# Five GpSimd additions and copies split into tiles, the residual addition moved to GpSimd, and the step orders rewritten, in a two-layer decoder on one core

## The chip, the core and the metric

One NeuronCore of a Trainium2 chip runs the whole program. The metric is the device time of one execution in microseconds (us); lower is better. Engines are named as in the profile: PE (matrix engine; PEld its weight loads), DVE (vector engine), ACT (scalar engine), POOL (GpSimd), SP (the queue that issues the DMAs). Each runs its own instruction list in order, and they meet only at semaphores.

## What is computed

128 sequences of 64 tokens, 128 features each, go through two layers with three sublayers each; each sublayer reads a layer norm of the running x and is added to x. This is cut to what bears on the change:

```python
x = x + mamba2_with_mlp(layernorm(x))            # layer 0, the "mixer"; its own MLP has bias b2
x = x + windowed_cross_attention(layernorm(x), ctx)
x = x + ternary_ffn(layernorm(x))                # bias fb2
x = x + attention_conv_attention(layernorm(x))   # layer 1, output bias ob
x = x + cross_attention(layernorm(x), ctx, mask)
x = x + top2_of_8_experts(layernorm(x))
```

## The kernel before

The batch is worked through in 16 groups of 8 sequences. A group is 4 tiles (T = 4) of 128 tokens; a tensor of a group is 128 partitions x 4 x 128 = 512 columns. Three chains of work treat a group one after the other: chain A (layer 0), chain B (the two attentions of layer 1), chain C (cross attention, experts, output). They are interleaved: while the loop body does A of group i, it does B of group i-1 and C of group i-2. Group 0's chain A runs alone, then comes a "fill" (A of 1 with B of 0), a loop of 14 passes, a "drain" (B of 15 with C of 14), and C of 15 alone.

Each chain is a generator that yields at named steps (A00 to A32, B00 to B16, C0 to C2, B20 to B26, E00 to E05, X0 to X8). A step of one name can have pieces on several engines. `ORDER` holds, for each engine and for fill, loop and drain, a string of letters: each letter lets that chain issue its next piece. So the strings alone decide what stands behind what in an engine's list.

The steps that matter here:

- A00: DVE takes the statistics of `xin`; POOL raises variances to the power -0.5 (`rsqrt`, L527), result `rs`.
- A02: DVE writes `h` from `xin` and `rs` (L759, four tile instructions), PE transposes each tile of `h` (L1482). A03: DVE writes `u` (L763); POOL writes `xb = xin + b2m` (L538, one instruction of 512 columns).
- A13: DVE writes `x1` (four tiles, each counts up `x1_ready`) and its statistics; POOL the rsqrt. A14: DVE adds `xb = xb + x1` (L853, 512 columns), then writes `h` from `x1` (L856); PE transposes `h`. A16: DVE adds the MLP's product to `xb`, giving `xA`.
- A17: statistics of `xA`. A27, A28: the same again; DVE writes `h` (L956), from it the quantised `xq`, which PE transposes (L1615). POOL writes `xb = xA + fb2` (L582). A31: PE transposes four tiles of the quantised activations (L1631), ACT copies each out of PSUM, PE multiplies it (L1637). A32: DVE writes `xB`.
- B00, B01: statistics of `xB`, rsqrt `frs` on POOL, DVE writes `fh` (L1011), PE transposes it (L1646). B02, B03: queries and keys, their low halves on DVE (L733). B04: PE scores, DVE row maxima, and on POOL `xo = xB + ob` (L593). B05 (POOL): `ctxTB`, a copy of `ctxT` as a multiplication by ones (L600). B16 (B06): PE weighs the values (L1743).
- C1: DVE adds `xo` and the projected attention into `xC` (L1087). E00, E01: statistics, `bh`, and on POOL `acc = xC + bh` (L612). X0 to X7: the experts; piece one of step Xe is the up product of expert e+1, piece two the down product of expert e (L1876).

SP loads `xin` of a later group once `u` and POOL's `xb` (L538) of the group in it are done.

## Time and profile before

| | |
|---|---|
| runs | 2642.4, 2650.04, 2656.5 us; median 2650.04 |
| profiled execution | 2648.69 us; its span from the first to the last instruction is 2646.6 us |
| busy share of the span | PE 83%, PEld 62%, DVE 72%, ACT 43%, POOL 16% |
| one pass of the loop | about 150.6 us (the first rsqrt of B00 starts at 1052.95, 1203.73 and 1353.53 us) |
| mean granted PE clock | 0.881 of full speed (full is 2.4 GHz, half is 1.2 GHz) |

A row of stretches gives, for each engine, the busy time and the count of instructions in it, then the granted clock of PE. A row of groups gives line, engine, operation, names and shapes, count, then the busy time in us and the mean ns of one, then the idle time of the engine just before them and what ended it. A row of the timeline gives start and length in us.

### The profile page before, as it was taken

What the parts mean: (1) busy time and instruction counts of PE and PEld (TensorE: products, weight loads), DVE (VectorE), ACT (ScalarE), POOL (GpSimd) and SP (SyncE); (2) the same over time, 40 slices, a digit from 0 to 9 for tenths busy, and PEclk for the clock granted to TensorE, in tenths of its full rate; (3) what the DMA queues carried; (4) which work ended last, traced back from release to release, by engine and by line L of the source; (5) the groups of instructions that cost most, each with busy time, mean ns of one, the idle gap of its engine ahead of it and who ended that gap; (6) DMA issues with size and microseconds to landing.
All of it is one profiled execution on the core that took longest, in us unless ns stands there. A gap on an engine that the chain in (4) does not pass through costs nothing.

```text
span 2646.6 us, 76547 instructions
## 1 busy us (share of the span) xinstructions
PE 2209.2 (83%) x30410; PEld 1637.9 (62%) x30410; DVE 1917.4 (72%) x6077; ACT 1141.3 (43%) x2019; POOL 412.9 (16%) x706
## 2 busy tenths in 40 slices
PE   2557788988988888988988898898888898898867
PEld 1335566766666666666666676666666666666655
DVE  4464778787777878787777878777787878777444
ACT  0242544545354443544454454535444354444221
POOL 2121202112111111112120211211111111210000
PEclk9777789898989988898998989898998889898677
DMA  4000000000000000000000000000000000000000
GB/s 107 7 5 7 1 14 6 10 10 2 14 7 14 6 14 6 8 8 6 14 6 14 6 10 10 2 14 7 14 6 14 6 8 8 6 4 6 4 5 5
DMA packets 64090, 27.95 MB, mean 11 GB/s; under 512 B 32600, under 2 KB 62624, under 8 KB 63728
## 3 DMA queue, kind: packets, MB, share of 16 engines
q1 hardware_dynamic: 57120, 20.88, 3.1%
q8 instruction: 266, 4.36, 0.7%
q10 hardware_dynamic: 6608, 1.92, 0.3%
q14 instruction: 96, 0.79, 0.1%
HBM read 18.60 MB, written 4.19 MB: 9 GB/s over the span
## 4 chain that ended last, share of the span: by engine, by line
issue 62%; PE 15%; POOL 10%; DVE 8%; ACT 3%; SPq 1%; POOLq 0%; DMA 0%; DVEq 0%; ACTq 0%
POOL prod L574 2%; POOL rs L527 2%; PE PB L1652 2%; PE PC L1876 2%; POOL room_seg L560 1%; DVE bh L1079 1%; POOL dp L548 1%; POOL dp L552 1%; PE PB L1743 1%; PE PA L1482 1%; DVE h L759 1%; POOL ctxTB L600 1%; POOL acc L612 1%; POOL xb L582 1%; SPq L455 1%
## 5 line engine op out<-in xcount | busy, mean ns | idle before, releaser
L1876 PE MATMUL PC<-mw,room_hidden 128*128 128x128 f32 x2048 | 260.9, 281 | 1.4 <-DVE acc L1205 1.3
L1876 PEld LDWEIGHTS PC<-mw,room_hidden 128*128 128x128 f32 x2048 | 241.4, 193 | 11.7 <-issue 6.0
L1031 DVE TENSOR_REDUCE nmx<-PB 128x16 f32<-128x1024 f32 x128 | 156.5, 1223 | 72.1 <-PE PB L1688 71.6
L1357 ACT ACTIVATE room_turn<-PB 128x512 f32<-128x512 f32 x256 | 138.9, 595 | 118.3 <-PE PB L1711 117.5
L1743 PEld LDWEIGHTS PB<-Vx,room_turn 128*64 128x64 f32 x4096 | 145.4, 151 | 69.1 <-ACT room_turn L1357 42.9
L1205 DVE SCALAR_TENSOR_TENSOR acc<-PC,cwt,acc 128x128 f32<-128x128 f32 x512 | 143.8, 344 | 50.1 <-PE PC L1876 49.4
L1743 PE MATMUL PB<-Vx,room_turn 128*64 128x18 f32 x4096 | 158.2, 222 | 23.2 <-ACT room_turn L1357 23.2
L527 POOL TENSOR_TENSOR rs<-var,mhalf 128x8 f32<-128x8 f32 (+1 forms) x64 | 75.5, 1179 | 577.3 <-DVE var L867 347.2
L1414 ACT ACTIVATE room_hidden<-PC,mb 128x512 f32<-128x512 f32 x128 | 87.7, 685 | 113.0 <-PE PC L1850 112.3
L1353 ACT ACTIVATE shift<-PB 16x256 bf16<-16x256 bf16 x128 | 47.9, 374 | 201.9 <-PE PB L1694 201.4
L1701 PE MATMUL PB<-shift,pick 80*128 80x256 bf16 x512 | 81.4, 283 | 51.8 <-ACT shift L1353 51.8
L1688 PEld LDWEIGHTS PB<-room_keys 32*64 32x64 f16 x4096 | 70.1, 108 | 76.6 <-issue 57.6
L1395 ACT ACTIVATE room_prob<-room_prob 128x512 f32<-128x512 f32 x128 | 77.7, 630 | 90.1 <-DVE room_prob L1113 90.1
L1848 PE MATMUL PC<-bhh,mw1h 128*128 128x512 f16 x256 | 103.2, 403 | 5.6 <-ACT room_hidden L1414 5.6
L1192 DVE TENSOR_SCALAR room_hidden<-PC,mb 128x512 f32<-128x512 f32 x128 | 95.6, 747 | 15.2 <-PE PC L1850 15.2
L1235 ACT ACTIVATE room_cturn<-PC 128x512 f32<-128x512 f32 x128 | 69.8, 592 | 83.6 <-PE PC L1816 83.5
L574 POOL TENSOR_TENSOR prod<-O,sc 128x192 f32<-128x192 f32 x128 | 60.4, 509 | 282.6 <-DVE sc L935 282.6
L1849 PE MATMUL PC<-bhl,mw1h 128*128 128x512 f16 x256 | 103.1, 403 | 0.0
L1688 PE MATMUL PB<-room_keys 32*64 32x64 f16 x4096 | 99.1, 200 | 4.6
L1850 PE MATMUL PC<-bhh,mw1l 128*128 128x512 f16 x256 | 102.9, 402 | 0.0
L1711 PE MATMUL PB<-room_keys 32*64 32x64 f16 x4096 | 96.7, 199 | 4.6
L1816 PE MATMUL PC<-ident,room_prob 128*128 128x128 f32 x512 | 91.3, 328 | 10.7 <-DVE room_prob L1104 9.0
(363 smaller groups left out, 5323.7 us busy)
## 6 DMA issues: line engine op xcount, KB each, us to landing
xin<-in_x_dram SPq DMA_DIRECT2D x16, 256.0 KB, 3.2
ctxn<-in_ctx_dram SPq DMA_DIRECT2D x16, 256.0 KB, 2.8
out_dram<-acc SPq DMA_DIRECT2D x16, 256.0 KB, 3.8
idsb<-in_itok_BxS_dram SPq DMA_DIRECT2D x32, 64.0 KB, 2.7
maskE<-in_mask_Bx1xSxS_ff_dram SPq DMA_DIRECT2D x16, 128.0 KB, 3.3
room_seg<-in_L_ffn_W_dram SPq DMA_DIRECT2D x1, 1024.0 KB, 8.1
w_in<-in_L_attn_W_in_dram SPq DMA_DIRECT2D x1, 274.0 KB, 2.8
w1m<-in_L_attn_mlp_w_dram ACTq DMA_DIRECT2D x1, 256.0 KB, 5.3
```

What stands on the lines that cost most here:

```text
L527: pool.tensor_tensor(dst, src, mhalf[:, 0:k], ALU.pow).then_inc(sig(done), 1)
L574: pool.tensor_tensor(prod[:, x_, t, :, :], O[:, t, :, :], sc[:, x_, t, :].unsqueeze(2).broadcast_to([P, 3, S]), ALU.mult).then_inc(sig("OW ...
L1031: v.tensor_reduce(nmx[:, t % 2, :], PB[:, :, :].rearrange("p k (a s) -> p (k a) s", s=S), AX.X, ALU.max, negate=True).then_inc(sig("shift_ ...
L1205: ins = v.scalar_tensor_tensor(acc[:, t, :], PC[:, 2, t * P:t * P + P], cwt[:, t, e - 1:e], acc[:, t, :], ALU.mult, ALU.add)
L1357: act.activation(PT[:, t % 2, q, :, :].rearrange("p a s -> p (a s)"), PB[:, q, :], ACT.Exp).then_inc(sig("PT_ready"), 1)
L1688: ins = mm(PB[S * b:S * b + S, j % 2, at:at + S], augT[rows_, t, 0, c_, S * b:S * b + S], augT[rows_, t, 1, c_, S * b:S * b + S], start=Fa ...
L1711: ins = mm(PB[S * h2:S * h2 + S, j % 2, at:at + S], augT[rows_, t, 1, 2 * cc + h2, S * b:S * b + S], augT[rows_, t, 0, 2 * cc + h2, S * b: ...
L1743: ins = mm(dst[S * b:S * b + S, VW * a_:VW * a_ + VW], src[:, t % 2, j % 2, 2 * (j // 2) + cc, S * b:S * b + S], vals[:, 2 * t + b, a_, :] ...
L1848: mm(PC[:, c_, :], hi, bhh[:, :], start=True, stop=False)
L1849: mm(PC[:, c_, :], hi, bhl[:, :], start=False, stop=False)
L1850: mm(PC[:, c_, :], lo, bhh[:, :], start=False, stop=True).then_inc(sig("w1_ps"), 1)
L1876: ins = mm(PC[:, 2, tile(t)], hid[:, e % 2, c_, tile(t)], mw2[:, 2 * e + c_, :], start=(c_ == 0), stop=(c_ == 1))
```

## The change

1. Five POOL instructions of 512 columns (L538 `xb`, L582 `xb`, L593 `xo`, L600 `ctxTB`, L612 `acc`) become four of 128 columns each. Each counts up its semaphore, so all waits on `xb_ready`, `xb2_ready`, `xo_ready`, `ctxTB_ready` and `xh_ready` now count four for a group. `xo` waits for each tile of `xB` instead of for all four. Every reader still waits for all four tiles.
2. The addition `xb = xb + x1` (L853) leaves DVE. POOL does it in a new step A14 as four tile instructions, each after a wait on its `xb` and `x1` tile. DVE's step A16 waits for all four.
3. All twelve order strings are rewritten.

```diff
-                pool.tensor_tensor(xb[:, :, :], xin[:, :, :], b2m[:, :].unsqueeze(1).broadcast_to([P, T, D]),
-                                   ALU.add).then_inc(sig("xb_ready"), 1)
+                for t in range(T):
+                    pool.tensor_tensor(xb[:, t, :], xin[:, t, :], b2m[:, :], ALU.add).then_inc(sig("xb_ready"), 1)
...
+                yield "A14"
+                for t in range(T):
+                    pool.wait_ge(sig("xb_ready"), i * T + t + 1)
+                    pool.wait_ge(sig("x1_ready"), i * 5 + t + 1)
+                    pool.tensor_tensor(xb[:, t, :], xb[:, t, :], x1[:, t, :], ALU.add).then_inc(sig("xb_sum"), 1)
                 yield "A17"
...
-                pool.wait_ge(sig("xB_part"), i * 4 + 4)
-                pool.tensor_tensor(xo[:, :, :], xB[:, :, :], ob[:, :].unsqueeze(1).broadcast_to([P, T, D]),
-                                   ALU.add).then_inc(sig("xo_ready"), 1)
+                for t in range(T):
+                    pool.wait_ge(sig("xB_part"), i * T + t + 1)
+                    pool.tensor_tensor(xo[:, t, :], xB[:, t, :], ob[:, :], ALU.add).then_inc(sig("xo_ready"), 1)
...
                 yield "A14"
-                v.wait_ge(sig("xb_ready"), i + 1)
-                v.tensor_tensor(xb[:, :, :], xb[:, :, :], x1[:, :, :], ALU.add).then_inc(sig("xb_sum"), 1)
                 v.wait_ge(sig("ln_rstd"), i * 4 + 2)
...
                 yield "A16"
-                v.wait_ge(sig("xb_sum"), i + 1)
+                v.wait_ge(sig("xb_sum"), i * T + T)
```

`ctxTB`, `acc` and the second `xb` are split in the same way. With the letters of the loop's strings replaced by the steps that they issue, the orders differ in these places (what is not shown is the same or moved by a step or two):

```
POOL before  B00 A00 A03 B20 B04 A07 A08 A12 B05 A13 A17 E00 E01 A23 A27 A28
POOL after   B00 A00 A03 B20 A07 A08 B04 A12 A13 A14 A17 B05 E00 E01 A23 A27 A28

DVE before   B00 A00 C1 B01 A02 A03 B20 B02 B02 B03 A05 B21 A06 ...
DVE after    B00 A00 B01 C1 A02 B02 B20 A03 A05 B02 B03 B21 A06 ...

PE before    ... A12 B25 B04 B26 B24 B05 B05 A14 B25 A15 B06 B26 B24 B04 A15 A15 B05 B05 ...
PE after     ... A12 B25 B04 B26 B24 B05 A14 B05 A15 B25 B06 B26 B04 A15 A15 B24 B05 B05 ...

PE before    ... B15 X5 B15 X5 B16 A31 X6 A31 A31 X6 X7 A31 A31 A31 A31 A31 X7
PE after     ... B15 B15 X5 X6 B16 X6 X7 A31 A31 A31 A31 A31 A31 A31 A31 X7
```

ACT's sequence has the same function changes, and so the same six table loads in a pass, before and after.

## Rows read from the trace of the kernel before

**Rows 1.** The page's first part, busy time of each engine.
```profile
PE 2209.2 (83%) x30410; PEld 1637.9 (62%) x30410; DVE 1917.4 (72%) x6077; ACT 1141.3 (43%) x2019; POOL 412.9 (16%) x706
```
**Rows 2.** Stretch of one loop pass (1204 to 1355 us).
```profile
1204.00:1355.00 151.00, 132.45 (x1901) 99.11 (x1900) 119.30 (x385) 70.96 (x126) 26.05 (x44) 0.92 0.04 9
```
**Rows 3.** Stretches inside the pass from 1204, read for PE's busy time and clock.
```profile
1204.00:1212.00 8.00, 5.29 (x17) 3.79 (x17) 7.76 (x34) 1.19 (x2) 4.16 (x4) 0.50 0.00 1
1239.00:1242.00 3.00, 2.01 (x68) 1.23 (x60) 2.84 (x7) 0.67 (x2) 0.00 (x0) 1.00 0.02 5
1243.00:1253.00 10.00, 9.46 (x67) 9.26 (x68) 7.91 (x17) 3.67 (x6) 2.15 (x2) 0.50 0.01 2
1260.00:1263.00 3.00, 2.65 (x10) 1.73 (x9) 2.88 (x5) 1.49 (x4) 0.00 (x0) 0.50 0.00 0
```
**Rows 4.** Groups of instructions on POOL, whole run.
```profile
L538 POOL TENSOR_TENSOR xb<-xin,b2m 128x512 f32<-128x512 f32 x16 | 20.2, 1261 | 0.0
L574 POOL TENSOR_TENSOR prod<-O,sc 128x192 f32<-128x192 f32 x128 | 60.4, 509 | 282.6 <-DVE sc L935 282.6
L552 POOL TENSOR_TENSOR dp<-dp,dq 128x16 f32<-128x16 f32 x112 | 25.1, 224 | 8.8
```
**Rows 5.** Groups of instructions on DVE, whole run.
```profile
L853 DVE TENSOR_TENSOR xb<-xb,x 128x512 f32<-128x512 f32 x16 | 11.0, 684 | 0.0
L856 DVE TENSOR_SCALAR h<-x,rs 128x128 f32<-128x128 f32 x64 | 13.9, 282 | 1.8 <-POOL rs L527 1.8
L759 DVE TENSOR_SCALAR h<-xin,mv,rs 128x128 f32<-128x128 f32 x64 | 31.8, 558 | 3.6 <-POOL rs L527 2.6
L763 DVE TENSOR_SCALAR u<-xin,mv,rs 128x128 f32<-128x128 f32 x64 | 17.8, 342 | 0.0
L956 DVE TENSOR_SCALAR h<-xA,mv,rs 128x128 f32<-128x128 f32 x64 | 32.8, 572 | 1.9 <-POOL rs L527 1.8
```
**Rows 6.** Timeline of POOL, then the chain, at step A02 (1206 to 1209 us).
```profile
1206.83 1.26 POOL L538 TENSOR_TENSOR xb<-xin,b2m 128x512 f32<-128x512 f32 x1
...
1206.97 1.12 issue
1208.09 0.85 DVE h L759 x3
```
**Rows 7.** Timeline of POOL, DVE and PE around step A14.
```profile
1255.68 1.01 POOL L527 TENSOR_TENSOR rs<-var,mhalf 128x4 f32<-128x4 f32 x1 [2.57 <-DVE var L850]
...
1257.11 0.69 DVE L853 TENSOR_TENSOR xb<-xb,x 128x512 f32<-128x512 f32 x1
1257.71 0.87 DVE L856 TENSOR_SCALAR h<-x,rs 128x128 f32<-128x128 f32 x4
...
1259.24 0.66 PE L1482 MATMUL PA<-ident,h 128*128 128x128 f32 x4
...
1261.04 1.11 PE L1816 MATMUL PC<-ident,room_prob 128*128 128x128 f32 x4 [0.35 <-DVE room_prob L1104]
```
**Rows 8.** Timeline of DVE in group 0, while POOL runs a row of instructions.
```profile
128.96 0.71 DVE L940 TENSOR_TENSOR Pm<-prod 128x256 f32<-128x256 f32 x1 [2.01 <-POOL prod L574]
131.00 0.42 DVE L940 TENSOR_TENSOR Pm<-prod 128x256 f32<-128x256 f32 x1 [1.33 <-POOL prod L574]
```
**Rows 9.** Timeline of DVE and PE at the ends of a loop pass.
```profile
1205.10 0.69 DVE L1087 TENSOR_TENSOR xC<-xo,PC 128x512 f32<-128x512 f32 x1
1206.18 1.17 PE L1646 MATMUL PB<-ident,fh 128*128 128x128 f32 x4 [1.84 <-DVE fh L1011]
1208.22 1.25 PE L1482 MATMUL PA<-ident,h 128*128 128x128 f32 x4 [0.88 <-DVE h L759]
...
1340.51 1.11 PE L1743 MATMUL PB<-Vx,room_turn 128*64 128x18 f32 x32 [0.79 <-ACT room_turn L1357]
```
**Rows 10.** Timeline of POOL, two rsqrts that stand behind moved or new work.
```profile
1278.57 1.01 POOL L527 TENSOR_TENSOR rs<-var,mhalf 128x4 f32<-128x4 f32 x1 [21.89 <-DVE var L867]
1289.58 1.01 POOL L527 TENSOR_TENSOR brs<-bvar,mhalf 128x4 f32<-128x4 f32 x1 [10.00 <-DVE bvar L1075]
```

More of the change, by code:

```diff
@@ L44 @@
 ORDER = {
-    "pool": "BAACBAAABAACCAAA",
-    "vector": ("BACBAACBBBACAAABACBCAAAABABCACBCCAABACCCBCBCCAABCACABBBCCBCBCCCBACBAACCCBACBCAACABCCBAAACC"
-               "AAAAACACABAACCAC"),
-    "scalar": ("CBABAAAACBABBAACABBCACCBBACCABBACCCBBACCAAABABCCCBBCBABBABBCABACBCACBACABCACBBCACACBAAABAA"
-               "ACAA"),
-    "tensor": ("CCBABBABACAABCBBCBCAABBCCABACBABBCBACBCCBBACABCCBAABBACBCCBCBCCABBABBBCACBBCBACBCACBBCCBCB"
-               "ACABCCBCBABAACACABCBCBACAACCAAAAAC"),
-    "fill_pool": "BAAABBAAAAAAA",
-    "fill_vector": "BABAABBABAABAABAAABAABABABAABBABAABABBBBAABABAAABABAAAAAAAAAAABBAAB",
-    "fill_scalar": "BABAABAABBAABBAAABBAABBABBAAAAABBBBAABBBBBAAAABBABBAABAAAABAAAABBA",
-    "fill_tensor": ("BBABABAABABBBBABAABABABBBBABBABABAABBABABBABBABBBAABBBBBBAABBAAABAABBBAAAAABAABAB"),
-    "drain_pool": "BCCBBC",
-    "drain_vector": "BBCCBCBBBCCBCCCBCBCCBCBCCCBBCCBCCBBCBCBCCBCCCCBCBCCCBCCBCCBCBCCCB",
-    "drain_scalar": "CBBBCBBCBCBCCCCBBCCCBBCCBBCCBCBCBCBBBCBBBCCCCBBCBCBCBCBCBB",
-    "drain_tensor": ("CCBBBCBBCCBCBBCCBCBCBCBCCBBBBCCBCBBCBCCBBCBCBCBCCBBCBBBCCCCBCBCBCBCBCBCBCBCBCBCBCBCCBBCB"),
+    "pool": "BAACAABAAAABCCAAA",
+    "vector": ("BABCABCAABBCAAABACBAAACABABCACCBCAABACCCBCBCCABACACABBBCCBCBCCCBABCCAACCBABCACACACCBACABCA"
+               "AAAACACBAAAACCAC"),
+    "scalar": ("CBABAAABAACBBACABABABCCCBCACABBACCCBABCCAAABACBCCBCBAABBBBBCAABCBCCABACABCACCBBAACACBAABAC"
+               "AAAA"),
+    "tensor": ("CCBABABBAABCACBBCBAABCBACCBACBABBCBACBCCBABACBCBAACBBCABCCBCBCCAABBBBBCACBBCBAACBCCBCBCBCB"
+               "CAACBCBCBCAABACACABBCCBCCAAAAAAAAC"),
+    "fill_pool": "BAAAAAABABAAAA",
+    "fill_vector": "BBAAABABBAABAABAAAAABABAABABBBABAABBBABBABABAABAABABABAAAAAAAAAABAA",
+    "fill_scalar": "BABAABABABABBAAAABBAAABBBABAABAABBBBBABABBAABAABABBABBAAABAABAAAAA",
+    "fill_tensor": ("BBAABBBAAABBBABABAABABABBBBBABBABABABABBBBBAABBBABAABBBBBBAABBBBAABAABABBAAAAAAAA"),
+    "drain_pool": "BCBBCC",
+    "drain_vector": "BCBCCBBBBCCBBCBCCBCBCCCBBCCCBBBBCBCCCBCCCBCCBCCCBCCBCCCCBCBCCCCBC",
+    "drain_scalar": "CBBCBBBCCBCBCCBCBBBCCCBBCCBBCCBCBBBBBCBBCBCCCCBBCCCBBCCBCB",
+    "drain_tensor": ("CCBBCBBBCCBCBBCCBBCBBCBBBCBCCBBCBBCBCBCBCBCBBBCBBCCBBCBCBCCBCCCBCBCBCBCCBCBCBCBCCBCBCBCC"),
 }
@@ L581, in chain_a @@
                 pool.wait_ge(sig("x2_ready"), i + 1)
-                pool.tensor_tensor(xb[:, :, :], xA[:, :, :], fb2[:, :].unsqueeze(1).broadcast_to([P, T, D]),
-                                   ALU.add).then_inc(sig("xb2_ready"), 1)
+                for t in range(T):
+                    pool.tensor_tensor(xb[:, t, :], xA[:, t, :], fb2[:, :], ALU.add).then_inc(sig("xb2_ready"), 1)
             def chain_b(i):
@@ L591, in chain_b @@
                     pool.wait_ge(sig("xC_sum"), i * 2 - 1)
-                pool.wait_ge(sig("xB_part"), i * 4 + 4)
-                pool.tensor_tensor(xo[:, :, :], xB[:, :, :], ob[:, :].unsqueeze(1).broadcast_to([P, T, D]),
-                                   ALU.add).then_inc(sig("xo_ready"), 1)
+                for t in range(T):
+                    pool.wait_ge(sig("xB_part"), i * T + t + 1)
+                    pool.tensor_tensor(xo[:, t, :], xB[:, t, :], ob[:, :], ALU.add).then_inc(sig("xo_ready"), 1)
                 yield "B05"
@@ L599, in chain_b @@
                 pool.wait_ge(sig("ctxT_ready"), i + 1)
-                pool.tensor_tensor(ctxTB[:, :, :], ctxT[:, :, :], ones[:, :].unsqueeze(1).broadcast_to([P, T, P]),
-                                   ALU.mult).then_inc(sig("ctxTB_ready"), 1)
+                for t in range(T):
+                    pool.tensor_tensor(ctxTB[:, t, :], ctxT[:, t, :], ones[:, :], ALU.mult).then_inc(sig("ctxTB_ready"), 1)
             def chain_c(i):
@@ L611, in chain_c @@
                     pool.wait_ge(sig("stored"), i * 16)
-                pool.tensor_tensor(acc[:, :, :], xC[:, :, :], bh[:, :, :], ALU.add).then_inc(sig("xh_ready"), 1)
+                for t in range(T):
+                    pool.tensor_tensor(acc[:, t, :], xC[:, t, :], bh[:, t, :], ALU.add).then_inc(sig("xh_ready"), 1)
             alone(chain_a(0))
@@ L1082, in chain_c @@
                 yield "C1"
-                v.wait_ge(sig("xo_ready"), i + 1)
+                v.wait_ge(sig("xo_ready"), i * T + T)
                 if not first(i):
-                    v.wait_ge(sig("xh_ready"), i)
+                    v.wait_ge(sig("xh_ready"), i * T)
                 v.wait_ge(sig("o_ps"), i * 2 + 1)
@@ L1186, in chain_c @@
                     if e == 0:
-                        v.wait_ge(sig("xh_ready"), i + 1)
+                        v.wait_ge(sig("xh_ready"), i * T + T)
                     if e < E:
```

10 lines of the change are left out of this document (5 added, 5 removed).

## The prediction

> **What bounds the kernel now.** The page's busy shares come first [rows 1]: PE leads with 83% of the span and DVE follows with 72%; POOL, which gets the new work, has 16%. Shares over the span mix the loop with fill and drain, so the second view is the stretch of one pass of the loop [rows 2]: of 151 us PE is busy 132.45, DVE 119.30, POOL 26.05. PE is short of full by some 18 us a pass, and the kernel is bound by PE's work plus PE's waits. Fourteen passes at about 150.6 us are 2108 us of the 2646.6; fill, drain and the chains that run alone are the other 538. A microsecond a pass is therefore 14 us, 0.5% of the run.
>
> The third view is PE's clock inside the pass [rows 3]. It is granted at 0.50, the 1.2 GHz level, from 1204 to 1212, from 1243 to 1253 and from 1260 to 1263; in between it is at 1.00. Before the second fall PE had been busy 2.01 of 3 us (1239 to 1242). The price of a slow stretch can be read at the same four transposes: 1.25 us at half clock [rows 9], 0.66 at full [rows 7], a factor of 1.9.
>
> The last view is PE's waits one by one. Those that the change touches are at the two ends of a pass: 1.84 us for `fh`, 0.88 us for the `h` of A02, 0.79 us for ACT's `room_turn` before B16 [rows 9], and 0.35 us for DVE's `room_prob` shortly after A14 [rows 7].
>
> **Part 1: five POOL instructions in four pieces each.** A 512-column instruction takes 1.261 us, a 192-column one 0.509, a 16-column one 0.224 [rows 4]. No row has 128 columns. On the line from 16 to 192 columns it is 0.224 + 112 x 0.00162 = 0.41 us, on the line from 16 to 512 it is 0.224 + 112 x 0.00209 = 0.46. I take 0.42, the side of the nearer row. Four pieces are 1.68 us (1.63 to 1.83) in place of 1.26: +0.42 us at each of five places, 2.1 us of POOL a group. POOL waits before every one of the rsqrts that follow, so this is hidden: 21.89 us before the rsqrt of A17 and 10.00 before that of E00 [rows 10]; without that cover each place would put 0.42 us on the chain. SP's queue waits on POOL's A03 and on `u`; its load of `xin` leaves later, because `u` moves behind B02 and B20, but it is wanted a whole pass later, and the loads behind it in that queue wait for later steps anyhow.
>
> What the pieces do to DVE matters more. At A02 POOL's `xb` runs from 1206.83 for 1.26 us; DVE's first `h` stops for 1.12 us and goes on at 1208.09, the instant POOL is done [rows 6]. So the four `h` cost 4 x 0.558 = 2.23 us of busy time, where the four `u`, the same form without company, cost 4 x 0.342 = 1.37 [rows 5]: 0.86 lost. The same loss stands at A28 in L956, 4 x (0.572 - 0.342) = 0.92 us, with POOL's other `xb`. In elapsed time the set of A02 takes 2.05 us (1206.90 to 1208.94); alone it would take 0.85 x 4/3 = 1.13 [rows 6].
>
> In pieces, DVE can start after one piece. What comes then depends on who is served next. If DVE keeps going, a set ends after 0.42 + 1.13 = 1.55 us: a gain of 0.5. If the engines take turns strictly, all four pieces stand between the tiles: 1.68 + 1.13 = 2.81, a loss of 0.8. One row speaks to this: within a row of 192-column POOL instructions a DVE addition took 0.71 us where its twin, 2 us later, took 0.42, so it waited for one and got in ahead of the next [rows 8]; it was alone, and says nothing of four in a row. A piece of 16 columns costs 0.224 us [rows 4], so about half of a piece's 0.42 us is start-up, in which a DVE tile may well fit. I take the middle: 2.05 as now, no gain and no loss, at both places (-0.5 to +0.8 each).
>
> **Part 2: the residual addition.** DVE loses 0.684 us a group [rows 5]. POOL gains 4 x 0.42 = 1.68 us, on two SBUF inputs. The place decides: POOL's order is A13, A14, so the pieces start when the rsqrt ends, at 1255.68 + 1.01 = 1256.69, and last until about 1258.4. DVE's row maximum of B04 ends at 1257.1, and then come the four `h` of the same step, 0.87 us, today undisturbed [rows 7]. From now on they share that time with the pieces, three of which are still to come: 0 to 3 x 0.42 = 1.26 us. By the loss of one tile behind one POOL instruction I take 0.9. DVE's sum at this place is -0.68 + 0.9 = +0.2 us (-0.68 to +0.58). Behind the waiting A14 on POOL stands only the rsqrt of A17, 20 us later [rows 10], and DVE's wait on `xb_sum` in A16 comes only once the MLP's products are done. PE's transposes of these `h`, at 1259.24 today, stand one B05 piece earlier in the new order, so a late `h` makes PE wait where it did not.
>
> The Trainium skill speaks against this part. Its page "SBUF — State Buffer", section "Who interferes with whom", says that a DVE instruction in a two-port mode or with two SBUF inputs and a reading POOL instruction exclude each other for a whole instruction. By that rule, the trace agrees, with the 1.12 us stop. Carried to strict turns at all three places it gives 0.8 + 0.8 + 0.58 - 0.6 (the orders, below) = +1.6 us a pass, that is 2673 us; this is the far end of the first rival.
>
> **Part 3: the orders.** At the start of a pass DVE now writes `fh` ahead of `xC` (L1087). Today `xC` starts at 1205.10 and `fh` 0.61 us later, and PE waits for `fh` [rows 9], so B01 comes 0.6 us earlier. But PE next waits for `h` of A02, which hangs on POOL's rsqrt and not on DVE. I take half: -0.3 (-0.6 to 0). DVE then waits for PE's B02 where it used to write `u`; PE has its own list full there, so I cost this at nothing; without that cover it is the length of `u`, 1.37 us [rows 5]. At the end of a pass the up product of expert 7 moves ahead of B16 and covers the 0.79 us wait [rows 9]. In exchange the eight pieces of A31 stand together, and the hand-over from transpose to ACT copy to product has nothing beside it: one PSUM hand-over is of the size of the 0.35 to 0.88 us waits of [rows 7, 9], I take 0.5, between none and two of them (1.0). Net -0.3 (-0.8 to +0.2). POOL's `xo` leaves the neighbourhood of B03 for that of A10, whose tiles wait for ACT anyhow, and `ctxTB` moves to A18: nothing.
>
> **The sum.** 0 + 0 + 0.2 - 0.3 - 0.3 = -0.4 us a pass, -6 us in 14 passes. In fill, drain and the lone chains the same collisions come with less PE work over them: +1 us for the lot. The profiled execution took 2648.69 us, 2.1 more than its span, and stands 1.35 under the median of 2650.04. 2650 - 5 = 2645 us.
>
> **The rivals.**
>
> *The moved addition slows the step that it was to relieve (slower).* The three remaining pieces alternate with `h`, PE's transposes come 0.6 us late, PE idles before them, and it does so right before the slow stretch that starts at 1260, which PE's thin work can lengthen. If that stretch grows by 3 us, work at a factor of 1.9 costs 1.4 us more. Together 2.0 us a pass, 28 in all: 2678 us. It decides once `h` (L856) is complete more than about 1 us after DVE reaches it. For it speaks the full stop [rows 6]; against it that PE has independent steps behind A14.
>
> *Pieces let DVE through (faster).* DVE waits for one piece and then keeps the port. A02 and A28 gain 0.5 us each, A14 0.68 - 0.42 = 0.26, and the start of the pass its full 0.6. That is 1.9 us a pass, 26 in all: 2624 us. For it speaks the one addition that got in [rows 8]; against it that it needed no second entry.
>
> *The orders cost more than the additions.* The A31 block exposes its hand-over at both ends, 1.0 us, and the 0.79 only moves into it: with the other terms 1.0 + 0.2 - 0.3 = +0.9 us a pass, 14 with the fill, 2664 us. For it speaks that PE already waits 0.79 us on ACT there [rows 9]; against it that the down product of expert 6 now stands ahead of the block, while the activations are still being made.
>
> **How the numbers follow.** A measurement of this kernel tells about 0.5% (13 us) from no change. The forecast, 2645 us with its own spread of 2632 to 2660, gets 0.42, of which 0.05 falls under 2637 and counts as faster. The faster rival gets 0.26, the slower one 0.22, the orders 0.10, half of it beyond 0.5%. So faster is 0.26 + 0.05 = 0.31, slower 0.22 + 0.05 = 0.27, and the rest, 0.42, is the same. The outer ends of all terms are -0.5 - 0.5 - 0.68 - 0.6 - 0.8 = -3.1 and 0.8 + 0.8 + 0.58 + 0 + 0.2 = +2.4 us a pass, 2607 and 2685 us with the fill; they leave no more than 2 in 10 outside, since the slow stretch can add to the upper one. I give 2608 to 2686.
>
> **What the profile after would show.** POOL's pieces at 0.41 to 0.46 us, POOL's busy time up by 16 x 3.8 = 61 us to about 474. The groups L759 and L956 with means near 0.34 us or near 0.56: whether DVE still stops. L856 above its 0.282. PE's wait for `fh` shorter by 0.6, and the 0.79 before B16 gone. The slow stretches still three in a pass and of the same length. The prediction is wrong if a stretch of half clock appears or vanishes (one of 10 us is worth up to 10 - 10/1.9 = 4.7 us a pass), or if the pass changes by more than 2 us through waits of which none is named here.

## The result and the profile after

The change made the kernel slower. Its four runs took 2716.94 to 2772.49 us, median 2740.16; four runs of the kernel before, on the same chip, took 2642.4 to 2656.5, median 2652.04. The ratio is 1.031, with a 95% interval of 1.020 to 1.042; ratios, here and below, leave out runs more than 1.5% above the fastest of their kernel, here the 2772.49. The forecast was 2645 us, range 2608 to 2686: the time lies outside it. The kernel is also less steady than before: its runs spread over 2%, at mean granted clocks from 0.863 down to 0.847.

The profiled execution took 2716.94 us, at the fast end. First the page of the kernel after, busy times, span and PE's granted clock in 40 slices; these lines answer to [rows 1]:

```profile
span 2715.1 us, 76969 instructions
...
PE 2275.9 (84%) x30410; PEld 1672.7 (62%) x30410; DVE 1917.1 (71%) x6061; ACT 1150.3 (42%) x2019; POOL 481.5 (18%) x1010
...
PEclk9777779888898988899898989889898989889687
```

PE has the same 30410 instructions as before and is busy 66.7 us longer (2275.9 against 2209.2). The span grew by 68.5 us. So nearly all that was lost is PE doing the same work more slowly, and almost nothing is new waiting. The mean granted clock, 0.881 before and 0.863 after, gives the size: 0.119 x 2 x 2646.6 = 630 us at half clock before and 0.137 x 2 x 2715.1 = 744 after, 114 us more. At the prediction's factor of 1.9 these are worth 114 - 114/1.9 = 54 of the 68.5 us, an estimate. DVE's busy time did not change at all (1917.1 against 1917.4), though 16 additions left it, and POOL's rose by 69 us.

Where in the run? The first POOL rsqrt of a pass, `frs`, marks its start. Before, the 14 distances between them are 148.6 to 153.2 us. After, they are, in order, 160.3, 160.4, 160.4, 160.4, 160.8, 155.1, 150.5, 150.2, 150.2, 155.0, 155.5, 150.5, 154.7 and 158.4. They sum to 2182.4 against 2115.6, +66.8; the first distance, the fill, adds 5.9, and the rest of the run gives 4.2 back. Passes of one program, with the same instructions and no branch between them, come in three lengths, about 150, 155 and 160 us (the last one takes 158.4).

Next, stretches of the kernel after as in [rows 2] (per engine busy time and count, then the granted clock): one slow pass, one fast pass.

```profile
621.00:782.00 161.00, 142.14 (x1902) 104.32 (x1900) 118.96 (x377) 71.85 (x126) 29.99 (x63) 0.87 0.03 9
1409.00:1559.00 150.00, 132.85 (x1899) 99.28 (x1899) 117.77 (x373) 71.30 (x126) 29.50 (x63) 0.92 0.04 9
```

The fast pass is that of [rows 2]: 132.85 us of PE at 0.92. The slow one has 9.3 us more PE busy time for the same work, at 0.87, and that is most of the 10.2 us by which it is longer (160.4 against 150.2). The stretches of half clock within them, which answer to [rows 3]; five of the slow pass, then two of the three of the fast one:

```profile
625.00:635.00 10.00, 10.00 (x24) 6.21 (x24) 5.83 (x23) 3.84 (x6) 2.13 (x4) 0.50 0.00 1
662.00:672.00 10.00, 9.21 (x93) 8.77 (x94) 8.90 (x18) 4.70 (x8) 0.91 (x1) 0.51 0.01 2
679.00:686.00 7.00, 6.96 (x50) 4.11 (x49) 4.16 (x8) 3.34 (x6) 0.00 (x0) 0.52 0.01 2
713.00:720.00 7.00, 6.43 (x48) 3.24 (x46) 3.25 (x8) 2.34 (x5) 1.69 (x4) 0.53 0.01 4
724.00:731.00 7.00, 7.00 (x95) 6.00 (x95) 4.36 (x17) 0.17 (x1) 0.00 (x0) 0.53 0.01 2
...
1407.00:1417.00 10.00, 7.76 (x26) 5.71 (x26) 7.41 (x35) 1.83 (x4) 4.34 (x6) 0.52 0.01 2
1464.00:1468.00 4.00, 3.99 (x40) 2.03 (x38) 3.78 (x7) 2.34 (x5) 0.00 (x0) 0.57 0.02 4
```

In the fast pass they last 10, 10 and 4 us, counted from 2 us before `frs`: the picture of before. In the slow pass the third lasts 7 (679 to 686, around the steps A14 and A15), two new ones follow at 713 and 724, directly behind the last piece of B13 (steps B14 to A21), and the first one of a pass that follows such a pass begins 3 to 4 us after `frs` (621.27) instead of 2 us before. That is 41 us at 1.2 GHz instead of 24. Work at half clock is slower by the factor 1.9 of the prediction, so 17 us more of it are worth 17 - 17/1.9 = 8 us. The kernel before has a light form of the same thing: in its four passes of 153.1 to 153.2 us the clock is also at half from 94 to 97 and from 128 to 131 us behind `frs`.

How the changed parts themselves came out is seen on POOL and DVE, in the timeline of the pass that starts at 1102.87; these lines answer to [rows 4, 6, 7]:

```profile
1106.00 1.69 POOL L539 TENSOR_TENSOR xb<-xin,b2m 128x128 f32<-128x128 f32 x4
1159.72 1.69 POOL L571 TENSOR_TENSOR xb<-xb,x 128x128 f32<-128x128 f32 x4
...
1106.07 1.71 DVE L765 TENSOR_SCALAR h<-xin,mv,rs 128x128 f32<-128x128 f32 x4 [0.16 <-POOL rs L527]
1159.87 0.33 DVE L1041 CAST shs<-nmx 128x16 bf16<-128x16 f32 x1
1160.24 0.38 DVE L1043 TENSOR_TENSOR shs<-nmx,shs 128x16 bf16<-128x16 f32 x1
1160.55 1.34 DVE L860 TENSOR_SCALAR h<-x,rs 128x128 f32<-128x128 f32 x4
```

Four pieces take 1.69 us, 0.42 each. At A02 DVE starts 0.07 us behind POOL, and its four tiles take 1.71 us: as long as the pieces, neither held up by more than a piece. At A14 it is `shs` of B04 that meets the first pieces (0.33 and 0.38 us), and `h` takes 1.34 us where it took 0.87 [rows 7]. The groups of the whole run, which answer to [rows 5]:

```profile
L882 DVE TENSOR_TENSOR O<-pf,iota 128x192 f32<-128x192 f32 x64 | 29.6, 522 | 0.5
L765 DVE TENSOR_SCALAR h<-xin,mv,rs 128x128 f32<-128x128 f32 x64 | 27.3, 486 | 5.9 <-POOL rs L527 5.9
L960 DVE TENSOR_SCALAR h<-xA,mv,rs 128x128 f32<-128x128 f32 x64 | 27.1, 482 | 1.3 <-POOL rs L527 1.1
L860 DVE TENSOR_SCALAR h<-x,rs 128x128 f32<-128x128 f32 x64 | 22.3, 407 | 1.1 <-POOL rs L527 1.1
```

The 11 us that the 16 additions took [rows 5] are spent again: `h` of A14 costs 8.4 us more (22.3 against 13.9), and the comparisons `O`, which now run while POOL copies `ctxTB` at A18, take 522 ns where they took 353 before, 11 us more in all. The `h` of A02 and A28 give 10 us back. And at the start and the end of a pass, on PE, what answers to [rows 9]:

```profile
1104.67 1.02 PE L1650 MATMUL PB<-ident,fh 128*128 128x128 f32 x4 [2.46 <-DVE fh L1015]
1106.59 1.72 PE L1486 MATMUL PA<-ident,h 128*128 128x128 f32 x4 [0.90 <-DVE h L765]
...
1245.77 1.11 PE L1747 MATMUL PB<-Vx,room_turn 128*64 128x18 f32 x32
...
1249.60 0.40 PE L1641 MATMUL PA<-f2T,room_chan 128*128 128x128 bf16 x4 [0.25 <-ACT room_chan L1239]
```

Both ends improved. PE transposes `fh` 1.80 us after `frs` starts (1104.67 - 1102.87) where it was 2.45 (1206.18 - 1203.73), and `h` of A02 after 3.72 where it was 4.49. The wait of 0.79 us before B16 is gone, and the block of eight A31 pieces shows one wait of 0.25. So every change of which the prediction made a cost was small, and three of them were good (the pieces' meeting with `h`, the start, the end). The loss is in the clock.

### The profile page after: what moved, and what is told of

Its sections match the earlier page's. It is cut to its first block, busy times and chain, and to the rows that moved or that the text cites. A ratio compares the mean times of both kernels' runs of the same rounds, so it can differ in the third digit from the quotient of the medians.

```text
span 2715.1 us, 76969 instructions
## 1 busy us (share of the span) xinstructions
PE 2275.9 (84%) x30410; PEld 1672.7 (62%) x30410; DVE 1917.1 (71%) x6061; ACT 1150.3 (42%) x2019; POOL 481.5 (18%) x1010
## 4 chain that ended last, share of the span: by engine, by line
issue 60%; PE 18%; POOL 12%; DVE 7%; ACT 2%; SPq 1%; POOLq 1%; DMA 0%; DVEq 0%; ACTq 0%
POOL prod L579 2%; PE PB L1656 2%; PE PC L1880 2%; POOL rs L527 1%; PE PA L1486 1%; POOL ctxTB L606 1%; DVE bh L1083 1%; PE PB L1747 1%; POOL dp L548 1%; POOL room_seg L560 1%; PE PA L1496 1%; POOL dp L552 1%; POOL xb L588 1%; DVE Vx L752 1%; POOL xb L571 1%
## 5 line engine op out<-in xcount | busy, mean ns | idle before, releaser
L1747 PEld LDWEIGHTS PB<-Vx,room_turn 128*64 128x64 f32 x4096 | 153.6, 158 | 55.3 <-ACT room_turn L1361 34.6
L1747 PE MATMUL PB<-Vx,room_turn 128*64 128x18 f32 x4096 | 166.8, 227 | 20.1 <-ACT room_turn L1361 20.1
L1692 PEld LDWEIGHTS PB<-room_keys 32*64 32x64 f16 x4096 | 71.0, 110 | 80.4 <-issue 61.2
L1239 ACT ACTIVATE bhT<-PC 128x512 f32<-128x512 f32 x64 | 38.2, 597 | 192.8 <-PE PC L1460 140.9
L1715 PEld LDWEIGHTS PB<-room_keys 32*64 32x64 f16 x4096 | 70.5, 112 | 50.3 <-issue 30.9
```

Source lines behind the costliest of these rows:

```text
L1239: act.activation(dst, src, ACT.Copy).then_inc(sig(done), 1)
L1692: ins = mm(PB[S * b:S * b + S, j % 2, at:at + S], augT[rows_, t, 0, c_, S * b:S * b + S], augT[rows_, t, 1, c_, S * b:S * b + S], start=Fa ...
L1715: ins = mm(PB[S * h2:S * h2 + S, j % 2, at:at + S], augT[rows_, t, 1, 2 * cc + h2, S * b:S * b + S], augT[rows_, t, 0, 2 * cc + h2, S * b: ...
L1747: ins = mm(dst[S * b:S * b + S, VW * a_:VW * a_ + VW], src[:, t % 2, j % 2, 2 * (j // 2) + cc, S * b:S * b + S], vals[:, 2 * t + b, a_, :] ...
```

## The experiments

Three parts can be told apart: the new instructions (split and moved addition), the orders of the three big engines, and the place of single steps. Runs of one batch shared a chip and its runs of the kernel before; ratios are against those. Where an edit takes a part of an order string, it is written with the letters' positions: positions up to 24, 31 and 41 (DVE, ACT, PE) are the **start** of a pass, up to 65, 61 and 78 its **middle** (with the steps around A14 and A15 up to 50, 48 and 60, and the steps from C2 on, with B13, behind them), and the rest its **tail**.

### Batch 1: instructions or orders

**The new instructions under the old orders.** POOL's strings of before get one A for the step A14, behind A13.

```diff
 ORDER = {                      # on top of the changed kernel
-    "pool": "BAACAABAAAABCCAAA",
+    "pool": "BAACBAAABAAACCAAA",
...                             # fill_pool likewise, the ten other strings as before
```

> The split instructions and the moved addition with the order strings of the kernel before (one letter added for the new step A14, right behind A13). Theory O (the rewritten orders are what costs, because they thin out PE's work near the cross attention's end, and PE's clock falls there in extra stretches of a pass): 2640 to 2665 us, passes of 150 to 153 us, half-clock stretches as before (10, 10 and 3 to 4 us). Rival P (the pieces and the moved addition cost by themselves, through the turns that DVE and POOL take): about 2700 us or more, passes of 155 to 160 us.

Measured: 2635.62 us (2633.67 to 2635.8), ratio 0.991 (0.989 to 0.993), faster. PE is back at 2208.5 us. Passes are 147.0 to 151.7 us. The instructions are not the cause; they are a gain.

```profile
PE 2208.5 (84%) x30410; PEld 1637.4 (62%) x30410; DVE 1911.0 (73%) x6061; ACT 1142.2 (43%) x2019; POOL 475.9 (18%) x1010
...
1352.00:1501.00 149.00, 132.29 (x1898) 99.11 (x1899) 117.25 (x372) 70.97 (x126) 28.80 (x62) 0.92 0.04 9
```

**The new orders with the old instructions.** POOL's strings of after lose the letter of A14; everything else of the code is that of before.

```diff
-    "pool": "BAACBAAABAACCAAA",   # on top of the kernel before
+    "pool": "BAACAABAAABCCAAA",
...                                # the eleven other strings as after
```

> The new order strings with the instructions of the kernel before (512-column POOL instructions, the addition on DVE in A14; the letter of POOL's A14 taken out). Theory O: 2700 us or more, passes of 155 to 160 us with extra half-clock stretches some 90 to 110 us into the pass. Rival P: within 0.5% of the kernel before.

Measured: 2699.02 us (2690.91 to 2706.55), ratio 1.014 (1.011 to 1.017). The orders alone make the kernel slower, with one pass of 163.9 us. A stretch of that pass has what the slow passes of the changed kernel have, more PE busy time at a lower clock:

```profile
773.00:936.00 163.00, 144.33 (x1899) 106.23 (x1899) 118.11 (x370) 71.85 (x126) 24.62 (x43) 0.85 0.03 8
```

**The changed kernel with POOL's copy `ctxTB` back at its old place,** ahead of A13 instead of beside A18.

```diff
-    "pool": "BAACAABAAAABCCAAA",
+    "pool": "BAACAABABAAACCAAA",
```

> The changed kernel with one letter of POOL's loop string moved: the copy ctxTB stands behind the rsqrt pair before A13 again (as in the kernel before), not beside DVE's one-hot comparisons of A18. Theory C (the copy beside A18 slows DVE by 0.8 us there, the comparisons take 1.95 us in place of 1.17, and this is what thins PE's work enough for the clock to fall some 90 us into the pass): 2640 to 2670 us, the comparisons back at 353 ns each, the new 0.41 us wait of PE for ccx gone. Rival (the thin place comes from other parts of the orders): 2700 us or more in spite of the undisturbed comparisons.

Measured: 2655.35 us, but 2639.03 to 2686.71 over ten runs; ratio 0.998 (0.995 to 1.001), without the two highest. In its profiled execution, one of these two (2684.01 us), the first six passes of the loop take 156.9 to 157.4 us, the seventh 154.7, and the others 148.2 to 150.3. With everything else new, the copy's old place takes away nearly the whole loss of the median, but slow passes remain in some runs.

### Batch 2: single steps put back

**The copy beside A18, with the old orders elsewhere:** the new instructions of batch 1, and on POOL alone the copy moved to where the change puts it.

```diff
-    "pool": "BAACBAAABAAACCAAA",
+    "pool": "BAACBAAAAAABCCAAA",
```

> The split instructions and the moved addition with the old orders (the kernel that took 2636 us), but with one letter of POOL's loop string moved: the copy ctxTB stands behind the rsqrt of A17, beside DVE's comparisons of A18, as in the changed kernel. Theory C (this place alone makes PE's clock fall about 90 us into a pass): 2670 us or more, most passes with an extra half-clock stretch there, 154 us and more. Rival (the copy's place costs only where the rest of the new orders has thinned PE's work already): 2630 to 2650 us, the comparisons at 520 ns instead of 354 and no more.

Measured: 2635.6 us (2634.11 to 2638.64, ten runs), ratio 0.996 (0.994 to 0.998), passes of 148.2 to 151.5. By itself the copy's new place costs nothing by the times (2635.62 without it), and at most 0.5% by the ratios (0.991 without it), which are from two chips. It slows `O` to 452 ns, 6.6 us of DVE time, and not to the 522 ns of the changed kernel.

**Copy back, and PE's and ACT's orders from C2 to B13 back,** directly ahead of the new half-clock stretches.

```diff
-    "pool": "BAACAABAAAABCCAAA",
+    "pool": "BAACAABABAAACCAAA",
...
-    "scalar": AFTER,
-    "tensor": AFTER,
+    "scalar": AFTER[:48] + BEFORE[48:61] + AFTER[61:],
+    "tensor": AFTER[:60] + BEFORE[60:78] + AFTER[78:],
```

> The changed kernel with the copy put back and, besides, PE's and ACT's letters from C2 to B13 in the old order (A18 B13 B13 A19 on PE, B12 C2 B13 A18 B13 B12 A19 on ACT). Theory R (the order there is the second half of the cause: ACT's second split of B12 comes late and PE idles before the last B13 pieces): the passes of 157 us go, all loop passes 149 to 152 us, 2610 to 2640 us. Rival F (a pass with the extra stretch hands the state on to the next, whatever stands there, and fill sets it): passes of 157 us remain, 2640 to 2690 us.

Measured: 2717.91 us (2689.91 to 2731.29), ratio 1.022 (1.015 to 1.028): worse than with the copy back alone. The new order at the place where the clock falls is not what makes it fall.

**The changed kernel with the old orders of the fill.**

```diff
-    "fill_tensor": AFTER,
+    "fill_tensor": BEFORE,       # and fill_pool, fill_vector, fill_scalar
```

> The changed kernel with the four fill strings of the kernel before, loop and drain as changed. Rival F (fill sets the state that the loop then keeps): no passes of 160 us from the start, 2680 us or less. Theory R: the passes of 160 and 155 us come as in the changed kernel, 2700 us or more.

Measured: one run, 2676.94 us. The fill takes 135.6 us instead of 139.8, and the loop begins with another mix of passes, 150.3 to 160.5 us. This is 40 us under the lowest run of the changed kernel, so the fill may bear on how many slow passes there are, as far as one run can tell; slow passes come all the same.

**The split alone,** the addition on DVE as before, all orders old.

```diff
-                yield "A14"
-                for t in range(T):
...
-                    pool.tensor_tensor(xb[:, t, :], xb[:, t, :], x1[:, t, :], ALU.add).then_inc(sig("xb_sum"), 1)
...
+                v.wait_ge(sig("xb_ready"), i * T + T)
+                v.tensor_tensor(xb[:, :, :], xb[:, :, :], x1[:, :, :], ALU.add).then_inc(sig("xb_sum"), 1)
```

> Old orders and the five split instructions alone; the addition stays on DVE in one instruction of 512 columns. Theory S (the gain of 0.9% of split and move together comes from the split, which lets DVE's h of A02 and A28 through 0.3 us sooner): 2630 to 2645 us. Rival (it comes from the addition's leaving DVE): no change against the kernel before, 2645 to 2660 us.

Measured: 2631.1 us (2629.2 to 2631.82), ratio 0.994 (0.990 to 0.997). The means of `h` at A02 and A28:

```profile
L757 DVE TENSOR_SCALAR h<-xin,mv,rs 128x128 f32<-128x128 f32 x64 | 25.5, 457 | 3.6 <-POOL rs L524 2.6
L954 DVE TENSOR_SCALAR h<-xA,mv,rs 128x128 f32<-128x128 f32 x64 | 27.4, 486 | 1.9 <-POOL rs L524 1.8
```

A group gains 4 x (0.558 - 0.457) + 4 x (0.572 - 0.486) = 0.75 us of DVE time by it, 12 us in 16 groups. If all of it reaches the time, it is most of the 16 us between the medians (2647.4 and 2631.1). The moved addition, on the same chip, is the 4.5 us from here to the 2635.6 above, with the copy's place in between: if anything it costs.

### Batch 3: start, middle and tail

On top of the new instructions under the old orders (0.991 in batch 1), each part of the three strings is made new by itself, then two together. The edit of the first:

```diff
-    "vector": BEFORE,
-    "scalar": BEFORE,
-    "tensor": BEFORE,
+    "vector": AFTER[:24] + BEFORE[24:],
+    "scalar": AFTER[:31] + BEFORE[31:],
+    "tensor": AFTER[:41] + BEFORE[41:],
```

**Start new.**

> The split instructions and the moved addition, with the old strings for POOL, fill and drain; of the loop's strings for DVE, ACT and PE only the first part, B00 to A10 or so, is the new one. The healthy base of this took 2636 us with loop passes of 149 to 152 us. Theory T (the extra half-clock stretches come from the end of the pass, where the new order lumps A31): 2625 to 2645 us here. Rival (they come from the start, where DVE now waits 2.3 us for B02): passes of 155 us and more, over 2660 us.

Measured: 2635.77 us (2629.84 to 2642.57), ratio 0.995 (0.993 to 0.998), passes up to 152.8.

**Middle new** (`BEFORE[:41] + AFTER[41:78] + BEFORE[78:]` on PE, and so on).

> The same base with only the middle of the loop's strings new, from A10 to B14, with A14 one step earlier on PE and A18 A19 side by side. Theory T: 2625 to 2645 us. Rival M (the middle is the cause: A14's transposes come in a place where PE idles anyway, the slow stretch there grows from 4 to 7 us, and the extra one at 90 us follows): over 2660 us.

Measured: 2645.06 us (2635.53 to 2662.65), ratio 0.999 (0.996 to 1.002). Three passes take 156.0 to 156.9 us.

**Tail new** (`BEFORE[:78] + AFTER[78:]` on PE).

> The same base with only the last part of the loop's strings new, from A21 and X0 on, with the block of eight A31 pieces on PE. Theory T: over 2660 us, passes of 155 us and more. Rivals: 2625 to 2645 us.

Measured: 2633.64 us (2631.62 to 2635.8), ratio 0.994 (0.992 to 0.996), passes up to 152.4. The tail, with the block of A31, is no cause by itself.

**Start and middle new, tail old** (`AFTER[:78] + BEFORE[78:]` on PE).

> The same base with the first part and the middle of the loop's strings new and the last part old. Theory T: 2625 to 2645 us, all passes under 153 us. Rivals: over 2660 us.

Measured: 2665.23 us (2646.27 to 2680.22), ratio 1.007 (1.004 to 1.010), passes of 157.5 and 159.0. Only the two kernels with the new middle have passes above 153 us, and the new start makes it worse.

### Batch 4: does the clock itself carry the loss?

**Filler on PE.** In the changed kernel PE gets three products of 128 x 256 more in every B13, between the second and the third piece, where it otherwise waits 1.89 us. Their result is overwritten and used by nothing.

```diff
+                        if t == 2 and k == 1:
+                            pe.wait_ge(sig("augT_ready"), (i * 2 + k) * T + t - 1)
+                            for _ in range(3):
+                                mm(PB[:, 1, 0:256], ident[:, :], fb1[:, 0:256], start=True, stop=True)
```

> The changed kernel, with three matmuls of 128x256 added on PE (their result is overwritten) between the second and the third piece of B13, where PE waits 1.9 us for DVE's aug. Some 1.4 us of extra PE work a pass. Theory G (PE's thin work there makes its clock fall in the extra stretches of 90 to 110 us into the pass, and that is the lost time): the stretches at 90 and 100 us go and the kernel gets faster in spite of the added work, 2640 to 2690 us. Rival (the fall there is a companion of something else, or the wait is not where it is decided): 2720 us or more.

Measured: 2678.0 us (2673.62 to 2681.11), ratio 1.010 (1.006 to 1.014). More work, and 62 us less than the changed kernel's 2740.16 (another chip; by the ratios, 1.010 against 1.031, two per cent). Eight of 14 passes are under 153 us, none is above 155.9. In the slow pass shown here only one extra stretch of half clock is left behind B13, from 1609 to 1616. A fast and a slow pass of it:

```profile
1212.00:1362.00 150.00, 133.88 (x1905) 100.08 (x1905) 117.73 (x373) 71.27 (x126) 29.66 (x62) 0.92 0.04 9
1513.00:1668.00 155.00, 137.80 (x1905) 102.90 (x1905) 118.48 (x375) 71.37 (x126) 29.81 (x63) 0.90 0.03 9
```

**The same filler where nothing is wrong,** in the kernel with the new instructions and the old orders.

```diff
+                        if t == 2 and k == 1:
...
+                                mm(PB[:, 1, 0:256], ident[:, :], fb1[:, 0:256], start=True, stop=True)
```

> The same filler in the kernel that has the change's instructions and the old orders and took 2636 us. Theory G: 2625 to 2640 us, since its few short stretches at 94 us go too and the filler hides in a wait of 1.6 us. Rival (filler on PE costs its full length): 2650 us and more, 1.4 us a pass.

Measured: 2637.32 us (2634.43 to 2640.68), ratio 0.994 (0.992 to 0.996). Here the filler gains nothing, and costs nothing by the times (2635.62 without it) or at most 0.3% by the ratios (0.991 without it, on another chip). More work on PE is no gain by itself; it gives time back only in the kernel that has the extra half-clock stretches.

**The changed kernel with the old middle** (start, tail, fill, drain and POOL's order new).

```diff
-    "tensor": AFTER,
+    "tensor": AFTER[:41] + BEFORE[41:78] + AFTER[78:],    # vector and scalar likewise
```

> The changed kernel with only the middle part (A10 to B14) of the loop's strings of DVE, ACT and PE put back; start, end, fill, drain and POOL's strings stay new. Theory M (the middle is needed for the loss): 2625 to 2650 us, no passes over 153 us. Rival (start, fill or POOL's string suffice): over 2670 us.

Measured: 2640.82 us (2637.47 to 2647.39), ratio 0.996 (0.994 to 0.998). All 14 passes are 148.2 to 152.1 us. The whole loss is gone.

**The split alone with the new tail,** to see whether a version beats both kernels.

```diff
-    "tensor": BEFORE,            # on top of the split alone
+    "tensor": BEFORE[:78] + AFTER[78:],                   # vector and scalar likewise
```

> A version meant to beat both kernels: only the five instructions are split, the addition stays on DVE, old orders but for the last part of the loop's strings (from A21 and X0 on), which is new. Expected 2622 to 2632 us; if it is no faster than the 2631 us of the split alone, the new end of the pass is worth nothing.

Measured: 2630.47 us (2629.41 to 2634.9), ratio 0.992 (0.989 to 0.995), the lowest time of all, though the split alone (0.994) can't be told from it.

### Batch 5: which half of the middle

**The changed kernel with the old order around A14 and A15 only.** In steps, PE's order goes back as follows, where the letters of DVE and ACT between A10 and the last A15 go back as well:

```diff
-  PE   B05 A14 B05 A15 B25 B06 B26 B04 A15 A15 B24 B05 B05 B25 A15
+  PE   B05 B05 A14 B25 A15 B06 B26 B24 B04 A15 A15 B05 B05 A15 B25
```

> The changed kernel with only the steps around A14 and A15 (A10 to the last A15) of DVE, ACT and PE in the old order. If this place decides (the slow stretch there grows from 4 to 7 us in bad passes, and the next fall follows from it): 2635 to 2660 us, no passes over 153 us. If the other place decides: over 2690 us.

Measured: 2638.35 us (2635.65 to 2641.2), ratio 0.996 (0.994 to 0.998), passes of 148.0 to 151.9. A stretch of one pass has the clock and PE time of [rows 2]:

```profile
906.00:1056.00 150.00, 132.79 (x1899) 99.85 (x1901) 117.87 (x373) 71.12 (x126) 29.40 (x62) 0.92 0.04 9
```

**The changed kernel with the old order of C2 to B13 only.**

```diff
-    "scalar": AFTER,
-    "tensor": AFTER,
+    "scalar": AFTER[:48] + BEFORE[48:61] + AFTER[61:],
+    "tensor": AFTER[:60] + BEFORE[60:78] + AFTER[78:],
```

> The changed kernel with only the steps from C2 to B13 of ACT and PE in the old order, the copy ctxTB left at its new place. If this place decides (PE's wait before the third piece of B13, 1.9 us instead of 1.6): 2635 to 2660 us. If the other place decides, as the 2718 us of the run with this place and the copy put back suggest: over 2690 us.

Measured: 2747.18 us (2735.34 to 2762.62), ratio 1.039 (1.033 to 1.045), passes up to 163.2. Nothing is mended. PE now waits for ACT too; the stretch and the wait:

```profile
929.00:1091.00 162.00, 144.58 (x1896) 106.62 (x1899) 117.26 (x365) 71.62 (x126) 29.13 (x62) 0.84 0.03 8
1017.11 2.08 PE L1756 MATMUL PC<-ewo,bhT 128*128 128x128 f32 x8 [1.85 <-ACT bhT L1236]
```

### All kernels side by side

The order around A14 and A15 sorts all nineteen profiled executions, the kernels before and after among them:

| order around A14, A15 | kernels | longest pass of each, us |
|---|---|---|
| new | after; orders only; copy back; copy and C2 to B13 back; old fill; new middle; new start and middle; filler; C2 to B13 back | 155.9 to 163.9 |
| old | before; instructions only; copy beside; split only; new start; new tail; filler in that; old middle; split with new tail; A14 and A15 back | 150.3 to 153.2 |

No kernel stands in the wrong row, though each stands there by one execution, and that of the copy back is one of its two highest. But the new order is the condition, not the whole size of the loss: alone it costs 0.4% (0.999 against the 0.995 of its neighbours), little more than the intervals allow, with the new start 1.2%, with all the rest 3.5% (1.031 against 0.996). The copy's place has almost as large a share: with all the rest new and only the copy back the ratio is 0.998. Each of the two new places alone makes at most 0.5%.

What the order does at A14 can be followed in the changed kernel. PE from B04's `shs` to the MLP's first products (L1567), in a slow pass; then the products alone in the fast pass:

```profile
517.30 0.28 PE L1698 MATMUL PB<-identb,shs 128*16 128x128 bf16 x2 [1.16 <-DVE shs L1043]
517.77 1.14 PE L1486 MATMUL PA<-ident,h 128*128 128x128 f32 x4 [0.18 <-DVE h L860]
...
520.50 3.78 PE L1567 MATMUL PA<-hT,w1m 128*128 128x512 f32 x4
...
1465.14 3.29 PE L1567 MATMUL PA<-hT,w1m 128*128 128x512 f32 x4
```

The same place with the old order there, and under it the clock in stretches of that pass (time, length, busy times, then the clock):

```profile
960.17 0.28 PE L1695 MATMUL PB<-identb,shs 128*16 128x128 bf16 x2 [0.84 <-DVE shs L1040]
...
962.16 0.77 PE L1483 MATMUL PA<-ident,h 128*128 128x128 f32 x4
962.73 2.23 PE L1817 MATMUL PC<-ident,room_prob 128*128 128x128 f32 x8
964.75 2.49 PE L1564 MATMUL PA<-hT,w1m 128*128 128x512 f32 x4
...
960.00:962.00 2.00, 1.33 (x34) 0.81 (x36) 1.97 (x8) 0.38 (x1) 0.91 (x3) 1.00 0.04 8
962.00:964.00 2.00, 1.94 (x25) 1.50 (x20) 1.93 (x4) 1.57 (x3) 0.00 (x0) 0.64 0.00 0
964.00:968.00 4.00, 4.00 (x36) 2.44 (x38) 1.71 (x3) 2.84 (x5) 0.00 (x0) 0.75 0.00 0
```

And the stretches of the slow pass of the changed kernel:

```profile
517.00:519.00 2.00, 1.43 (x8) 0.88 (x9) 1.97 (x8) 0.43 (x2) 1.04 (x3) 0.98 0.00 0
519.00:521.00 2.00, 1.96 (x37) 1.34 (x35) 1.93 (x5) 1.02 (x2) 0.00 (x0) 0.50 0.03 8
521.00:524.00 3.00, 3.00 (x4) 0.90 (x3) 1.85 (x3) 1.83 (x4) 0.00 (x0) 0.50 0.00 0
```

The clock falls at about the same point in both, some 2 us after `shs`. With the old order PE then has eight transposes of `room_prob` ahead of the products, and meets the products when the clock is on its way back: 2.49 us. With the new one the products come first, four large instructions at half clock: 3.78 us, and 3.29 even in the fast pass. The `h` put forward gains nothing, since PE gets each of its tiles only as DVE writes it (1.14 us against 0.77). These local costs are not the loss: the fast pass takes 150.2 us with them, and the pass with the old order 150.2 without.

Some 30 us later, behind B13, the slow pass's clock falls again. What PE does just before that does not decide it. Two stretches of 7 us of the changed kernel, one before the fall in a slow pass and one at the same place in the fast pass, each with what followed:

```profile
546.00:553.00 7.00, 3.92 (x38) 3.16 (x36) 5.67 (x25) 3.65 (x8) 1.01 (x1) 1.00 0.24 57
553.00:560.00 7.00, 6.52 (x45) 3.42 (x46) 2.84 (x7) 2.15 (x6) 1.69 (x4) 0.51 0.01 4
...
1489.38:1496.38 7.00, 3.92 (x38) 3.16 (x36) 5.68 (x25) 3.65 (x8) 1.01 (x1) 1.00 0.25 57
1496.00:1503.00 7.00, 5.94 (x90) 3.69 (x89) 4.79 (x27) 3.43 (x8) 1.70 (x4) 1.00 0.01 4
```

The same 38 matmuls in the same 3.92 us of busy time at full clock, and then half clock in one pass and full clock in the other. So something that these 7 us don't show decides the fall: what lay further back, or the exact time at which the pass began. No run tells these apart. The longer third stretch is not what decides it. The kernel with the new middle alone shows that, first in a pass of 156.0 us, then in one of 150.6:

```profile
963.00:966.00 3.00, 3.00 (x5) 1.04 (x4) 2.36 (x4) 1.80 (x4) 0.00 (x0) 0.50 0.00 0
967.00:993.00 26.00, 22.55 (x398) 19.00 (x398) 17.57 (x62) 14.36 (x25) 1.94 (x2) 1.00 0.13 32
994.00:1000.00 6.00, 5.85 (x42) 3.09 (x43) 2.51 (x5) 1.74 (x4) 1.69 (x4) 0.50 0.02 4
...
1417.00:1423.00 6.00, 5.81 (x45) 3.20 (x46) 5.50 (x13) 3.02 (x6) 0.80 (x2) 0.50 0.01 3
1424.00:1512.00 88.00, 78.41 (x1161) 59.69 (x1159) 67.53 (x231) 40.31 (x73) 10.18 (x19) 1.00 0.05 13
```

In the first the third stretch is short (3 us) and the clock falls again at 994; in the second it is long (6 us) and the clock stays full to the end of the pass. Behind a slow pass the first half-clock stretch begins 3 to 4 us after `frs` instead of 2 before it, so a pass hands something on to the next. That this is what makes the runs of five equal slow passes is argued and not shown.

What is shown is the place (the old order there takes the slow passes away, at whatever else was new in these kernels) and that the loss is half clock. By what step the order at A14 and A15 makes the clock fall behind B13, in some passes and not in others, stays open, as does how the copy's place comes into it; no run here separates the single moves of A14 and A15.

## Why the prediction was wrong

**The step that failed is Part 3, the orders.** It costed each move as a wait, at the two ends of the pass, and gave the middle nothing, with PE's clock taken as it was: "The slow stretches still three in a pass and of the same length." The measured cost of the orders on top of the new instructions is the step from 0.991 to 1.031, some 4% (on two chips), against the -0.6 us a pass forecast. It needs the order around A14 and A15, which the prediction named only for a late `h`, and it is paid as 17 us more of half clock in a slow pass. The move of `ctxTB` to A18, which the prediction put at nothing, is nothing by itself (2635.6 us) but not in the changed kernel, which comes down to 0.998 without it. The prediction's own condition for being wrong, a stretch of half clock that appears, worth up to 4.7 us a pass, is what happened: two appeared and one grew, 10 us a pass.

**The waits that Part 3 named were judged well.** `fh` came 0.65 us earlier (0.6 forecast), and `h` of A02 0.77 earlier where 0.3 in all was taken; the 0.79 us before B16 vanished against 0.25 in the A31 block (0.5 taken). New start and new tail by themselves took 2635.77 and 2633.64 us, as long as the old orders (2635.62), so what these waits gave back is too little to be seen in the time.

**Part 1, the pieces.** 0.42 us each was right, 1.69 us for four (1.68 forecast); POOL's busy time is 481.5 instead of about 474, mainly since a piece of `ctxTB` at A18, beside `O`, takes 0.57 us in the median, and at its old place 0.46. How DVE gets on beside pieces was taken at "no gain and no loss", 2.05 us; it was 1.71, between going through (1.55) and the middle. The `h` means of 457 to 486 ns lie between the 340 and 560 asked about. The term was mis-sized by 0.35 us at each of two places, and most of the split's gain, 0.6%, can come from it.

**Part 2, the moved addition.** Forecast +0.9 us on DVE at A14, net +0.2. Measured in elapsed time: `h` +0.47, `shs` +0.36 (0.33 and 0.38 us against 0.17 and 0.18 elsewhere), less 0.69: +0.14 us. The size was right, but nearly half of the loss fell on `shs`, which the prediction did not name and for which PE waits 1.16 us in the slow pass shown, where it waited 0.52 before and 0.84 with the old order there. In time it is at most 0.2%.

**Turns between DVE and POOL.** The trace after shows the two engines sharing in time: pieces of 0.42 us and tiles of 0.43, both rows done after 1.7 us, where strict turns would have given 2.81. The rule that the prediction took from the Trainium skill, page "SBUF — State Buffer", section "Who interferes with whom", is that one engine blocks for the other's whole instruction. The 512-column instruction bears it out [rows 6]. The pieces do so only in part: no tile is held for more than about one piece, but 1.13 us of tiles and 1.68 us of pieces are both done in 1.71 us, so the two engines also work at the same time, and here the measurement decides. The 2673 us worked out from strict turns lie nearer to the measured time than the forecast does, but by luck: the pieces cost nothing of the kind.

**The rivals.** The first one was right in what it feared, the third stretch grown by 3 us (4 to 7), and wrong in its cause and in what follows: without the moved addition the orders alone do it (1.014), and with the addition and the old order there it does not happen. It stopped at 2678 us because it priced one longer stretch and not the two new ones behind B13. The second, that pieces let DVE through, is about half true by itself (0.994 instead of 0.990) and was hidden. The third, that the A31 block costs more, fell with the new tail's 0.994. The range's upper end, 2686 us, allowed a stretch to grow but not to multiply.
